# State-space block on one core: the first convolution tap added by an accumulating DMA

### What is the reference?

```python
xn = _layernorm(x, axis=-1)
xz = jnp.einsum('bsd,ed->bse', xn, W_in)
x_inner, z = jnp.split(xz, 2, axis=-1)
xc = jnp.transpose(x_inner, (0, 2, 1))
conv = lax.conv_general_dilated(xc, conv_w, window_strides=(1,), padding=[(3, 0)], feature_group_count=512)
x_conv = jax.nn.silu(jnp.transpose(conv + conv_b[None, :, None], (0, 2, 1)))
...                                   # s_C = second half of x_conv @ W_x.T
h = DECAY * h + xt                    # scan over the 1024 tokens, xt from x_conv
y = h * jnp.einsum('bsn,dn->bsd', s_C, jnp.exp(B_log))
y = y * jax.nn.silu(z)
y = jnp.einsum('bsd,od->bso', y, W_out)
resid = xn + y
...                                   # layer norm of resid -> attn
out = x + attn + (_mx_quantize(xn) @ _mx_quantize(ffn_w).T + ffn_b)
```

### What was edited?

The addition on GpSimd becomes a DMA that GpSimd's queue issues and that adds `tap0` into `xc`, from on-chip memory to on-chip memory, 128 rows of 1021 floats. It counts 16 on a semaphore of its chunk, and the waits of ScalarE for it are rewritten to these four semaphores. Nothing else is changed; the order of every list stays.

```diff
-        conv_ready = sem("conv_ready")
+        conv_ready = [sem(f"conv_ready{c}") for c in range(NCH)]
...
                 wait(pool, tap1_done, NCH * b + c + 1)
                 n = SEQ - (TAPS - 1)
-                pool.tensor_tensor(xc[:, c, TAPS - 1:], xc[:, c, TAPS - 1:], tap0[:, c % 2, 0:n],
-                                   ALU.add).then_inc(conv_ready, 1)
+                pool.dma_start(xc[:, c, TAPS - 1:], tap0[:, c % 2, 0:n], accum_op=ALU.add).then_inc(conv_ready[c], 16)
...
-                wait(act, conv_ready, NCH * b + c - 1)
+                if c < 2:
+                    wait(act, conv_ready[c + 2], 16 * b)
+                else:
+                    wait(act, conv_ready[c - 2], 16 * (b + 1))
                 act.activation(tap0[:, c % 2, :], src, ACT.Copy, scale=cw[:, c, 0:1]).then_inc(taps_ready, 1)
...
-                wait(act, conv_ready, NCH * b + c + 1)
+                wait(act, conv_ready[c], 16 * (b + 1))
                 act.activation(xc[:, c, :], xc[:, c, :], ACT.Silu).then_inc(xc_ready, 1)
```

### What did one profiled run look like?

One profiled execution on the slowest core, in us unless ns is written; L12 is line 12 of the kernel. 1 busy time (PEld: TensorE's weight loads), 2 busy tenths in 40 slices (PEclk: granted clock), 3 DMA queues, 4 the chain that ended last, 5 costly groups with the idle time before them and its releaser, 6 DMA issues.

```text
span 267.3 us, 3185 instructions
## 1 busy us (share of the span) xinstructions
PE 223.8 (84%) x1124; PEld 180.5 (68%) x1124; DVE 219.4 (82%) x348; ACT 141.5 (53%) x223; POOL 167.5 (63%) x115
## 2 busy tenths in 40 slices
PE   0369982969999999799999997899999998589940
PEld 0347851448888867588888864788888677479930
DVE  3799999997769799978699999797798979544364
ACT  2796673464751718644964356818917263350630
POOL 1427859996029497990496979940895959531142
PEclk9999999797999999999999999999999999979996
DMA  7954000000000000005202000001010000022004
GB/s 231 299 175 149 1 2 0 0 1 0 2 0 0 1 2 0 1 0 159 78 0 81 0 0 0 1 2 72 8 69 12 0 0 2 0 78 78 2 0 157
DMA packets 10775, 11.15 MB, mean 42 GB/s; under 512 B 648, under 2 KB 10120, under 8 KB 10760
## 3 DMA queue, kind: packets, MB, share of 16 engines
q1 hardware_dynamic: 9488, 9.96, 11.3%
q10 hardware_dynamic: 1272, 0.99, 1.3%
HBM read 6.76 MB, written 4.19 MB: 41 GB/s over the span
## 4 chain that ended last, share of the span: by engine, by line
PE 38%; DVE 30%; ACT 11%; issue 10%; POOL 8%; DMA 1%; POOLq 0%; ACTq 0%; DVEq 0%
PE obank L782 12%; DVE hy L948 10%; PE slot L693 5%; PE slot L692 5%; PE slot L691 5%; DVE xc L922 4%; PE slot L687 4%; DVE hy L961 3%; DVE nmu L986 2%; ACT xn L541 2%; ACT sq_out L607 2%; DVE bn L859 2%; POOL nmr L367 2%; PE obank L693 2%; PE obank L691 2%
## 5 line engine op out<-in xcount | busy, mean ns | idle before, releaser
L376 POOL TENSOR_TENSOR xc<-xc,tap 128x1021 f32<-128x1021 f32 x16 | 46.4, 2897 | 24.4 <-DVE xc L922 24.3
L782 PE MATMUL obank<-w_out_t,hy 128*128 128x256 f32 x256 | 61.5, 384 | 0.0
L691 PE MATMUL slot<-xn_hi,w_in_lo 128*128 128x512 f32 x128 | 55.0, 429 | 3.7 <-DVE xn_lo L911 2.6
L384 POOL TENSOR_TENSOR hy<-hy,sz 128x1024 f32<-128x1024 f32 x16 | 49.6, 3098 | 9.0 <-ACT sz L585 6.8
L692 PE MATMUL slot<-xn_lo,w_in_hi 128*128 128x512 f32 x128 | 51.9, 405 | 0.0
L693 PE MATMUL slot<-xn_hi,w_in_hi 128*128 128x512 f32 x128 | 51.7, 404 | 0.0
L782 PEld LDWEIGHTS obank<-w_out_t,hy 128*128 128x128 f32 x256 | 47.2, 193 | 5.3
L922 DVE SCALAR_TENSOR_TENSOR xc<-slot,cw,xc 128x1023 f32<-128x1023 f32 (+1 forms) x32 | 40.4, 1268 | 3.9 <-ACT tap L578 3.5
L948 DVE TENSOR_TENSOR_SCAN hy<-decay,xc 128x1024 f32<-128x1024 f32 x16 | 43.4, 2716 | 0.1
L691 PEld LDWEIGHTS slot<-xn_hi,w_in_lo 128*128 128x128 f32 x128 | 24.9, 194 | 14.6 <-issue 4.2
L976 DVE SCALAR_TENSOR_TENSOR rs<-x_in,rstd,obank 128x256 f32<-128x256 f32 x32 | 15.1, 471 | 20.0 <-PE obank L782 20.0
(11 more groups left out here) (100 smaller groups left out, 446.1 us busy)
## 6 DMA issues: line engine op xcount, KB each, us to landing
y<-fx SPq DMA_DIRECT2D x7, 512.0 KB, 2.9
x_in<-L_attn_x SPq DMA_DIRECT2D x3, 1024.0 KB, 5.6
x_in<-L_attn_x SPq DMA_DIRECT2D x2, 512.0 KB, 4.1
rs<-L_attn_W_in SPq DMA_DIRECT2D x2, 512.0 KB, 9.3
w_out_t<-L_attn_W_out SPq DMA_DIRECT2D x1, 512.0 KB, 12.0
y<-fx SPq DMA_DIRECT2D x2, 256.0 KB, 2.1
fx<-L_ffn_weight ACTq DMA_DIRECT2D x1, 256.0 KB, 5.2
xc<-L_attn_B_log ACTq DMA_DIRECT2D x1, 256.0 KB
```

Source lines behind the costliest of these rows:

```text
L376: pool.tensor_tensor(xc[:, c, TAPS - 1:], xc[:, c, TAPS - 1:], tap0[:, c % 2, 0:n], ALU.add).then_inc(conv_ready, 1)
L384: pool.tensor_tensor(hy[b % 2][:, c, :], hy[b % 2][:, c, :], sz[:, :], ALU.mult).then_inc(hsz_ready, 1)
L691: pe.matmul(dst, w_lo, m_hi, start=first, stop=False)
L782: mm = pe.matmul(bank[:, 0:DM], hy[b % 2][:, c, tok], w_out_t[:, c, :], start=c == 0, stop=c == NCH - 1)
```

### What were the times without the change?

| what | us |
|---|---|
| runs | 270.1, 268.88, 270.26 (median 270.1) |
| profiled execution, its own time | 269.1 |
| span of its profile | 267.3 |
| PE busy | 223.8 (84%) |
| DVE busy | 219.4 (82%) |
| POOL busy | 167.5 (63%) |
| ACT busy | 141.5 (53%) |
| GpSimd's 16 additions of the first tap | 46.4, mean 2.897 each |
| DMA queues | 11.3% and 1.3% of 16 engines' span |

### Did it help?

Run time went down by 1.3%.

| | device time, us | runs |
|---|---|---|
| before | 270.18 median (268.88 to 270.85) | 4 |
| after | 266.25 median (265.75 to 266.68) | 4 |

The ratio is 0.9868, 95% interval 0.9838 to 0.9898: the change makes the kernel 3.9 us faster. The prediction said 280 us (270 to 295).

A forecast was written before the change was run, and what follows sets the result against it. It took a chain from engine to engine (VectorE's taps, addition, ScalarE's SiLU, VectorE's scan) as the bound; 5 to 6 us lost less 2 gained, about 3 net in each of four batches, summed to about 10: 280 us, range 270 to 295.

The forecast's parts named there:

- The step that failed: Landing of the accumulating DMA: 1.5 to 2 times plain transfers' 2.9 and 4.1 us, 5 to 8, say 7 us against 2.
- The loss side: Added DMA latency delays VectorE's scans and ScalarE: 5 to 6 us lost a batch, before 2 gained.
- Chunk 0: Its scan on VectorE: 2.1 us of slack against 5 us of added latency, so it moves by about 3 us.
- Chunk 2: Before its scan at 151.87: about 3 us of slack, part really a wait for chunk 3's addition; loses about 2 us.
- Chunk 3 holding ScalarE for 1 us: Chunk 3's SiLU, waiting for the DMA, may hold ScalarE for another 1 us.
- The first chunk of all: First batch: no slack, pays nearly the full 5 us at least once, less its share.
- The gain side: GpSimd and VectorE stop holding each other up: about 1.1 us for chunk 3, as much for chunk 1, up to 2 a batch.
- The other side: DMA lands within 4 us, fits the slack; freed port and GpSimd give 1 to 1.5 us a batch: 265 us; faster 0.14.

### Why was the prediction wrong?

The prediction said 280 us, slower by 10; measured were 266.25 against 270.18, faster by 3.9. It had two sides: the DMA gives back time in which GpSimd and VectorE hold each other up (up to 2 us a batch), and its latency delays the scans (5 to 6 us a batch, 3 net). Both mechanisms are in the runs. The second was sized wrongly, and of the first the prediction priced the wrong row.

**The main cause of the measured gain: one addition in four was a link in a chain in which GpSimd and VectorE work in turns.** It is that of chunk 3. Before the change, in batch 2, VectorE's scan of chunk 1 ran from 148.95 to 151.24. GpSimd's addition for chunk 3 was issued at 148.97, stood still until that scan ended, worked until 153.0, and the scan of chunk 2 (from 151.87, 3.30 us instead of 2.23) stood still meanwhile. Then GpSimd's gate for chunk 1 (the product of the scanned chunk with its gate) had to wait for that scan, and VectorE's `nmu` (a 128x4 operation on row sums, 2.27 us instead of 0.14) for the gate. These are the first scan and the gate in the timeline before the change:

```profile
148.95 2.29 DVE L948 TENSOR_TENSOR_SCAN hy<-decay,xc 128x1024 f32<-128x1024 f32 x1
...
152.98 4.36 POOL L384 TENSOR_TENSOR hy<-hy,sz 128x1024 f32<-128x1024 f32 x1
```

The gate needs 2.4 us for itself and shows 4.36. From the start of the scan of chunk 1 to the operation behind `nmu` it took 8.33 us (148.95 to 157.28); after the change it takes 6.89 (149.36 to 156.25), 1.44 less. The addition's work, from the scan's end at 151.24 to 153.02, was 1.8 us and is out; 0.3 us come back, since the gate, which stood ready before and took 2.17 us behind its scan (155.17 to 157.34), now starts afresh and takes 2.47 (151.65 to 154.12). The order is now scan, gate, scan, and `nmu` waits for nothing. With chunk 3 alone added by DMA the kernel took 263.12 us (before: 269.29), with only the other three chunks added by DMA 271.57, slower than before, so the net gain comes from chunk 3 alone. With chunk 3's addition cut to an eighth of its columns and left on GpSimd, with no DMA at all, it took 263.37 (before: 269.74). So the DMA's virtue is not that it relieves a busy engine but that this addition no longer takes a turn between two scans.

The Trainium skill, page "SBUF — State Buffer", section "SBUF: two separate sides", says that VectorE and GpSimd share a pair of ports, that the instruction that starts first holds it for its whole length while the other "fully blocks", and that this holds of VectorE instructions with two inputs in on-chip memory, against a GpSimd instruction that reads there, or in certain fast modes. The scan here has two such inputs (`decay` and `xc`), and the traces agree: an addition over 128 columns beside a scan was busy 2.47 us, and ended 0.2 us behind the scan.

**The step that failed: the landing time of the DMA, 7 us assumed, 4.6 measured.** I took the plain transfers of 512 KB (2.9 and 4.1 us) and multiplied by 1.5 to 2 because the DMA reads two operands, and then took a value in the upper half. The product begins at 1.5 times 2.9, 4.4 us, and not at the 5 that I wrote: 4.6 lies in the product and outside of the range as written. The sum is too small for its terms, too. 3 us for chunk 0, 2 for chunk 2 and up to 1 for chunk 3, less 2 gained, are 3 to 4 a batch and 12 to 16 in four; I wrote 10, with no figure for what the first and the last batch change. The loss side, term by term (slack is how much later a chunk's addition could have ended without making its scan late):

- Chunk 0: I read 2.1 us of slack against 5 us more latency, so 3 us lost in each batch. The latency grew by 2.6 us and its scan was late by 0 us in batch 1 and by 0.7 us in batches 2 and 3. The slack itself was read rightly: 2.6 less 2.1 is 0.5.
- Chunk 2: I gave it 3 us of slack and added another 2 us of loss. The trace before the change has 2.3 us between the end of its SiLU at 149.55 and the start of its scan at 151.87, or 3.5 until 153.0, when that scan moved on. The loss is none in batches 1 to 3. In batch 2 the data came 0.45 us late for VectorE, but by then GpSimd's gate was running until 154.1, and the scan would have stood still until then anyway. What the DMA loses there and what the freed chain gains overlap, so at this landing time the loss is not to be added. In batch 0 the same scan waits 1.12 us, and there it isn't hidden: from the scan of chunk 1 to the statistics behind that of chunk 2 the full change took 6.80 us, and with chunk 3 alone by DMA it was 4.38. Part of this is made up before batch 1 begins.
- Chunk 3 holding ScalarE for 1 us: none. Its SiLU ended at 155.5, and the squares behind it on ScalarE wait for `nmu` until 156.3. With the addition of chunk 3 left out altogether the kernel took 262.88 us (before: 269.74), which the measurement doesn't tell from the 263.12 with chunk 3's DMA (before: 269.29).
- The first chunk of all: I said no slack, nearly the full 5 us. The scan came 3.1 us late, since the data of this first DMA could be used only 5.5 us behind its issue. This is the largest loss that is left at the end: with this single addition put back on GpSimd the kernel took 262.4 us (before: 269.29), 3.6 us better than with all sixteen moved, going by the ratios 0.9735 and 0.9868.

At a later landing each of these terms is real. With a plain DMA of the same rows issued ahead of each, chunk 0 of batch 2 had its data 1.2 us later and chunk 2 had them 1.3 later. Both scans waited that much longer, the SiLU of chunk 3 held ScalarE's squares for 1.4 us, and the kernel took 276.41 us, slower than before (269.29); that kernel also moves twice the bytes through GpSimd's queue, so not all of it need be the landing. So the paths of the loss were the right ones, and the size was not.

**The gain side came near in size, in part by luck.** Up to 2 us a batch was said, 1.1 for chunk 3 and as much for chunk 1. The 1.1 is the scan's standing still, 3.30 us against 2.23. That did not go away: the scan stands still behind the gate instead of behind the addition, and takes 3.98 us in batches 1 and 3 and 3.46 in batch 2. What went away is the 2.1 us for which `nmu` stood still; less the 0.7 that the scan stands still more (batches 1 and 3) that is the gain of 1.4 to 1.5 in each of batches 1 to 3. For chunk 1, an addition on VectorE for the layer norm's result had stood still until GpSimd's addition of the tap ended (at 140.60 in batch 2); it fell from 2.24 to 1.22 us. These are the two in batch 2 before:

```profile
136.49 4.11 POOL L376 TENSOR_TENSOR xc<-xc,tap 128x1021 f32<-128x1021 f32 x1
...
139.45 2.24 DVE L1004 TENSOR_TENSOR fx<-fx,rs 128x1024 f32<-128x1024 f32 x1
```

By the starts of the scan of chunk 1 this is worth 1.0 us in batch 2 and 0.7 in batch 3, and it pays for the 0.7 us of the late scan of chunk 0.

**The other side was named, and given too little room.** The prediction gave 265 us for a DMA that lands within 4 us and so fits the slack. It lands in 4.6, a little beyond, and the time is 266.25 all the same, since the gain pays for the half microsecond of chunk 0 that is left over. An estimate for the low end of my own product, 4.4 us, would have said so: it is 2.4 us more than the addition's 2.0, so chunk 0 loses 0.3 us a batch against a gain of up to 2. The error was to work out the loss for 7 us alone and to call slower likely by it.

The Trainium skill, page "DMA: Bandwidth & Descriptors", section "Anatomy of one DMA — SWDGE (gpsimd) path", gives 2.0 us plus the bytes at 436 GB/s for a DMA from this queue. An estimate from that page for these 522,752 bytes (510.5 KB) is 3.2 us, 1.2 us more than the addition and so inside the slack of 2.1; by the page alone the forecast would have been the other one. The page's fit is not one for accumulating DMAs, and the one here was measured at 4.6 us, so the measurement decides.

### What carries over to other kernels?

Where GpSimd and VectorE alternate, look for the GpSimd operation that stands between two VectorE operations of the chain: its work is a link of the chain, while its own standing still costs nothing, so its busy time overstates it. Move that one off and leave the others. Here four moved additions of sixteen gave more than all sixteen, and a single one, with nothing beside it to hide its latency, cost about half of what the other fifteen gave. When a latency is uncertain and the slack lies within its span, let the chances say so, and don't add a loss that falls into a time in which the engine would stand still anyway.

### What did the runs show of the hardware?

- An accumulating DMA of 510.5 KB (128 rows of 4084 bytes) within on-chip memory landed after 4.6 us (median of sixteen, 4.5 to 6.0), with 0.87 us of GpSimd for its issue.
- A scan held back GpSimd's arithmetic (an addition of 2.00 us was busy for 4.05 beside one), but hardly this DMA: issued at 149.61, in the midst of a scan that ended at 151.65, it took 0.86 us of GpSimd and let the SiLU start at 154.47, 4.86 us later, where the DMA issued ahead of that scan took 4.62.
- Two DMAs issued one behind the other, 0.6 us apart, overlapped: the second landed 5.4 us (median) behind its own issue, against 4.6 without the first, and not after twice the time.
